# A nearest-centre smoothing and 1x1 convolution: the difference to the centre formed by DMA in place of VectorE

## The diff under test

`image` is kept with its sign turned: ScalarE's copy from PSUM now has the scale -1. Once a `near` buffer is free, a DMA of 512 KB, issued by SyncE, copies the block's -x^T from `image` to it (`spread`), within SBUF. The gathers wait for that copy instead of for TensorE, and add the centre rows onto what is there (`compute_op=ALU.add`), so that `near` holds the difference when they land. VectorE's `differences` and its semaphore go; `weigh` waits for the gathers themselves, and `move` subtracts `image` where it added it.

```diff
--- before.py
+++ after.py
@@ -93,6 +93,7 @@
         s_setup_pe = sem("s_setup_pe")
         s_load = [sem(f"s_load{n}") for n in range(2)]
         s_store = [sem(f"s_store{n}") for n in range(2)]
+        s_spread = [sem(f"s_spread{n}") for n in range(3)]
         s_near = [sem(f"s_near{n}") for n in range(3)]
         s_table = sem("s_table")
         s_sim = sem("s_sim")
@@ -109,7 +110,6 @@
         s_sum = sem("s_sum")
         s_count = sem("s_count")
         s_centre = sem("s_centre")
-        s_delta = sem("s_delta")
         s_dist = sem("s_dist")
         s_alpha = sem("s_alpha")
         s_moved = sem("s_moved")
@@ -151,12 +151,22 @@
                 sp.wait_ge(s_result, (h + 1) * OC)
                 sp.dma_start(out_v[b, :, :, p0:p0 + PIX], result[:, h % 2]).then_inc(s_store[h % 2], 16)
 
+            def spread(h):
+
+                wait(sp, s_back, KC * (h - 2))
+                sp.wait_ge(s_image, h + 1)
+                sp.dma_start(near[:, h % 3].rearrange("p t c -> p (t c)"),
+                             image[:, h % LAG].rearrange("p t c -> p (t c)")).then_inc(s_spread[h % 3], 16)
+
             load(0)
             load(1)
+            sp.wait_ge(s_setup_pe, KC + 1)
             for i in range(STEPS + 1):
                 g, h = i, i - LAG
                 if inside(h - 1):
                     store(h - 1)
+                if inside(h + 3):
+                    spread(h + 3)
                 if inside(g) and inside(g + 2):
                     load(g + 2)
                 if inside(g - 1) and g % BLOCKS == 0:
@@ -186,11 +196,12 @@
                 if h % BLOCKS == 0:
                     pool.wait_ge(s_table, 16 * (h // BLOCKS + 1))
                 pool.wait_ge(s_index, h + 1)
-                wait(pool, s_back, KC * (h - 2))
+                pool.wait_ge(s_spread[h % 3], 16 * (h // 3 + 1))
                 for t in range(T):
                     pool.indirect_dma_start(
                         near[:, h % 3, t, :], None, tables[h // BLOCKS % 2],
                         bass.IndirectOffsetOnAxis(ap=index[:, h % LAG, t:t + 1], axis=0),
+                        compute_op=ALU.add,
                     ).then_inc(s_near[h % 3], 16)
 
 
@@ -223,7 +234,7 @@
 
                 wait(act, s_moved, T * (g - LAG + 1))
                 act.wait_ge(s_xt, 2 * g + 2)
-                nc.scalar.activation(image[:, g % LAG], xt_ps[:, :, :], ACT.Copy).then_inc(s_image, 1)
+                nc.scalar.activation(image[:, g % LAG], xt_ps[:, :, :], ACT.Copy, scale=-1.0).then_inc(s_image, 1)
 
             def upper_x(g):
 
@@ -231,7 +242,7 @@
                 nc.scalar.activation(x_hi[:, g % 2, :, 0:C], xt_ps[:, :, :], ACT.Copy).then_inc(s_x_hi, 1)
 
             def weigh(h):
-                act.wait_ge(s_delta, h + 1)
+                act.wait_ge(s_near[h % 3], 16 * T * (h // 3 + 1))
 
                 wait(act, s_moved, T * (h - 1))
                 for t in range(T):
@@ -289,7 +300,7 @@
                 for t in range(T):
                     nc.vector.scalar_tensor_tensor(near[:, h % 3, t, :], near[:, h % 3, t, :],
                                                    alpha[:, h % 2, t:t + 1], image[:, h % LAG, t, :],
-                                                   ALU.mult, ALU.add).then_inc(s_moved, 1)
+                                                   ALU.mult, ALU.subtract).then_inc(s_moved, 1)
 
             def ties(g):
                 dve.wait_ge(s_sim, g + 1)
@@ -343,11 +354,6 @@
                 nc.vector.tensor_scalar(centre[:, :], sum_ps[:, 0:C], count[:, 1:2], None,
                                         ALU.mult).then_inc(s_centre, 1)
 
-            def differences(h):
-                dve.wait_ge(s_near[h % 3], 16 * T * (h // 3 + 1))
-                nc.vector.tensor_tensor(near[:, h % 3], near[:, h % 3], image[:, h % LAG],
-                                        ALU.subtract).then_inc(s_delta, 1)
-
             for i in range(STEPS):
                 g, h = i, i - LAG
                 if inside(h):
@@ -367,8 +373,6 @@
                     centres(g // BLOCKS - 1)
                 if inside(g):
                     lower_x(g)
-                if inside(h + 2):
-                    differences(h + 2)
 
 
         @block.tensor
```

## The computation

```python
sim = jnp.einsum('bchw,nc->bnhw', _l2_normalize(features, axis=1), _l2_normalize(centroids, axis=1))
idx = jnp.argmax(sim, axis=1)
mask = jax.nn.one_hot(idx, N, axis=1, dtype=features.dtype)
sum_x = jnp.einsum('bnhw,bchw->bnc', mask, features)
count = jnp.sum(mask, axis=(2, 3))[:, :, None]
cent = sum_x / jnp.maximum(count, 1.0)
delta = jnp.einsum('bnhw,bnc->bchw', mask, cent) - features
alpha = jnp.exp(-jnp.mean(jnp.square(delta), axis=1, keepdims=True))
x = features + alpha * delta
out = jnp.einsum('bchw,oc->bohw', x, fc_w[:, :, 0, 0]) + fc_b[None, :, None, None]
return jax.nn.relu(out)
```

## The kernel as it stood

| | |
|---|---|
| time, median of 3 runs | 4290.69 us (4288.76 to 4298.75) |
| the profiled execution: time; span in the profile | 4285.52 us; 4283.7 us |
| granted TensorE clock | 0.991 of full speed |
| busy, share of the span | PE (TensorE) 90%, DVE (VectorE) 88%, ACT (ScalarE) 72%, POOL (GpSimd) 53% |
| chain that ended last | DVE 61%, issue 14%, PE 10%, ACT 8%, DMA 3%, POOL 2% |
| `near` difference, L348, DVE | 512 instructions, 622.4 us, mean 1216 ns |
| gathers, L191, POOL | 2048 instructions, 2272.0 us, mean 1109 ns |
| DMA queues q1 (loads, stores); q0 (gathers) | 39.0%; 21.7% of 16 engines' span |

### One profiled run, no edit

One profiled execution on the slowest core, in us unless ns is written; L12 is line 12 of the kernel. 1 busy time (PEld: TensorE's weight loads), 2 busy tenths in 40 slices (PEclk: granted clock), 3 DMA queues, 4 the chain that ended last, 5 costly groups with the idle time before them and its releaser, 6 DMA issues.

```text
span 4283.7 us, 78442 instructions
## 1 busy us (share of the span) xinstructions
PE 3866.2 (90%) x26630; PEld 3489.8 (81%) x26630; DVE 3766.5 (88%) x7226; ACT 3069.8 (72%) x7689; POOL 2273.6 (53%) x2057
## 2 busy tenths in 40 slices
PE   8899999999999999999999999999999999999876
PEld 7788888888888888888888888888888888888755
DVE  7798898989989899898999989899898998989865
ACT  4577777777777777777777777777777777777766
POOL 0255555555555555555555555555555555555565
PEclk9999999999999999999999999999999999999989
DMA  4466666666666666666666666666666666666554
GB/s 117 146 199 193 193 198 193 195 190 198 195 193 198 193 198 194 193 197 190 196 196 197 195 194 195 192 200 195 194 196 192 199 195 191 195 194 195 182 162 153
DMA packets 379405, 812.18 MB, mean 190 GB/s; under 512 B 49712, under 2 KB 51328, under 8 KB 379008
## 3 DMA queue, kind: packets, MB, share of 16 engines
q1 hardware_dynamic: 280704, 538.59, 39.0%
q0 software_dynamic: 98304, 268.57, 21.7%
HBM read 537.22 MB, written 269.75 MB: 188 GB/s over the span
## 4 chain that ended last, share of the span: by engine, by line
DVE 61%; issue 14%; PE 10%; ACT 8%; DMA 3%; POOL 2%; DVEq 0%; ACTq 0%; POOLq 0%; SPq 0%
DVE near L290 19%; DVE x_lo L332 14%; DVE moved_lo L307 11%; PE back_ps L430 8%; DVE near L348 7%; ACT moved_hi L220 6%; DVE best_rank L317 4%; DVE tied L312 3%; POOL near L191 2%; DMA near<-centre_table,index 2%; DVE index L325 2%; PE xt_ps L405 1%; ACT x_hi L231 1%; DVE mask L323 1%; ACT image L226 1%
## 5 line engine op out<-in xcount | busy, mean ns | idle before, releaser
L191 POOL DMA_INDIRECT near<-centre_table,index x2048 | 2272.0, 1109 | 1989.1 <-PE back_ps L430 1198.2
L220 ACT ACTIVATE moved_hi<-back_ps 128x512 fp32r<-128x512 f32 x1024 | 558.3, 596 | 942.6 <-PE back_ps L430 942.5
L396 PEld LDWEIGHTS sim_ps<-class_t,stage 128*128 128x128 f32 x8192 | 994.9, 192 | 47.9 <-issue 7.5
L307 DVE TENSOR_TENSOR moved_lo<-back_ps,moved_hi 128x512 fp32r<-128x512 f32 x1024 | 701.4, 687 | 338.3 <-ACT moved_hi L220 338.0
L396 PE MATMUL sim_ps<-class_t,stage 128*128 128x80 f32 x8192 | 980.3, 273 | 7.1 <-DVE tied L300 5.6
L430 PE MATMUL back_ps<-ident,near 128*128 128x128 f32 x4096 | 565.4, 282 | 363.4 <-DVE near L290 363.4
L290 DVE SCALAR_TENSOR_TENSOR near<-near,alpha,image 128x256 f32<-128x256 f32 x2048 | 852.6, 477 | 1.0 <-ACT alpha L242 1.0
L441 PE MATMUL conv_ps<-moved_hi,w_hi 128*128 128x512 f32 x2048 | 819.9, 400 | 15.2 <-ACT moved_hi L220 15.0
L238 ACT ACTIVATE junk<-near 128x256 bf16<-128x256 f32 x2048 | 823.2, 414 | 3.6 <-DVE near L348 3.6
L441 PE MATMUL conv_ps<-moved_hi,w_lo 128*128 128x512 f32 x2048 | 818.7, 400 | 0.0
L430 PEld LDWEIGHTS back_ps<-ident,near 128*128 128x128 f32 x4096 | 443.7, 142 | 447.9 <-DVE near L290 447.2
(11 more groups left out here) (45 smaller groups left out, 3163.0 us busy)
## 6 DMA issues: line engine op xcount, KB each, us to landing
stage<-in_x_dram SPq DMA_DIRECT2D x512, 512.0 KB, 4.0
out_dram<-result SPq DMA_DIRECT2D x512, 512.0 KB
near<-centre_table,index POOLq DMA_INDIRECT x2048
centre_table<-centre SPq DMA_DIRECT2D x16, 80.0 KB, 1.6
near<-in_L_conv_fc_w_dram SPq DMA_DIRECT2D x1, 256.0 KB, 2.6
near<-in_L_conv_centroids_dram SPq DMA_DIRECT2D x1, 80.0 KB, 2.0
bias<-in_L_conv_fc_b_dram SPq DMA_DIRECT2D x1, 1.0 KB, 2.5
```

Source lines behind the costliest of these rows:

```text
L191: pool.indirect_dma_start(near[:, h % 3, t, :], None, tables[h // BLOCKS % 2], bass.IndirectOffsetOnAxis(ap=index[:, h % LAG, t:t + 1], ax ...
L220: nc.scalar.activation(moved_hi[:, k], back_ps[k][:, :], ACT.Copy).then_inc(s_moved_hi, 1)
L307: nc.vector.tensor_tensor(moved_lo[:, k], back_ps[k][:, :], moved_hi[:, k].bitcast(FP32), ALU.subtract).then_inc(s_moved_lo, 1)
L396: last = nc.tensor.matmul(sim_ps[:, t, :], stage[:, g % 2, k, t * P:(t + 1) * P], class_t[:, k, :], start=(k == 0), stop=(k == KC - 1))
```

## A guess before measuring

VectorE was taken to bound the 8.03 us step; without its 1.22 us difference, a loop through alpha holds about 7.6 us. 0.44 us x 477 steps = 210 us, so about 4,085 us; range 4,055 to 4,620 us.

## Timing with the edit

New time over old: 0.9609, so faster.

| | before | after |
|---|---|---|
| time, median | 4290.89 us | 4122.92 us (4120.15 to 4130.97) |
| ratio, 95% interval | | 0.9609 [0.9598, 0.9621] |
| span of the profiled execution | 4283.7 us | 4129.2 us |

The change makes the kernel 168 us faster. The profiled execution of after is the longest of its four.)

What follows compares the result with a forecast made beforehand.

Steps and rivals of the forecast that it cites:

- VectorE's pass set the step: VectorE, full step of 8.03 us: the 1.22 us difference stood right before the next move; removing it saves 0.44 us.
- it falls no lower than 7.6 us: Full step: move, turn back, ScalarE's copies and weighing, and alpha form a loop of about 7.6 us; TensorE needs almost 7.5.
- about 477 steps gain 0.44 us each, 210 us: Whole kernel: about 477 steps run with both halves filled, each 0.44 us shorter, 210 us in all.
- the last image costs what it did before: Last image: given no term of its own; the sum counted only about 477 steps with both halves filled.
- a gather might grow by up to 0.55 us without harm: GpSimd: it waited 2.67 us before the first of four gathers, so each may cost 0.55 us more.
- The way to slower: DMA engines: accumulating gathers take 3.6 us, not 1.8; the 8.4 us sum becomes the period, about 4,470 us; with milder forms four in ten.
- 1.6 had been estimated: DMA queues: the added copy moves as much as one load, about 1.6 us per step.

## Looking back

### Why the prediction was right, and which of its terms were off

The forecast was 4,085 us, 205 us faster; the kernel gained 168 us. The main cause is the one that was argued: VectorE was the limit of a full step, and a step fell from 8.03 to 7.59 us because its 1.22 us pass, which stood between the last input and the next move, went away.

- **That VectorE's pass set the step, and that 0.44 us of it were to be had: right.** With an idle pass of the same length put back on VectorE alone, which waits for nothing, the step was 8.03 us again, and the first 480 blocks took 3895.7 us against 3900.9 before the change and 3708.8 after. GpSimd was nearly full there as well, but the move waited for alpha in only 8 of some 345 steps.
- **That it falls no lower than 7.6 us, since alpha, the move, TensorE and ScalarE's copies form a loop: right as to the length.** Without the copy and with plain gathers, so with VectorE freed and nothing added, the step was 7.59 us as well. No run shortened the loop itself, so that it is this loop and not TensorE's own work is read from the trace and not shown by an experiment: in the changed kernel VectorE waits for alpha in 351 of 362 steps (0.34 and 0.59 us in the two shown). The two limits lie close together: with nothing added TensorE was busy in 2455 of 2500 us.
- **That about 477 steps gain 0.44 us each, 210 us: the steps gained it, the images did not.** The first 480 blocks gained 192 us. With plain gathers and no copy they gain 261 us (3639.6 us), since they then also lose nothing at the boundary of an image; the changed kernel gives up 69 us of that. The sum knew neither the 45 us that such losses took before the change nor the 67 us that they take after it, so that it comes near 192 us is in part luck. An accumulating gather takes 1.58 us on GpSimd, and 4 x (1.58 + 0.30) = 7.5 us leave nothing of the step, so what it waits for the copies (39.4 us in 2800) and for a new image's centres (28.1 us) is for the most part never made good. With the back half one block later, so that the centres are there in time, 45 of the 69 us came back.
- **That the last image costs what it did before: this term failed.** The sum had only full steps in it. The reserve of GpSimd (2.67 us before a step's first gather) was read in a step of 8 us; the last blocks have no front half and took 6.4 us each before (197.9 us for 31). There GpSimd's 7.5 us set the pace: 234.8 us, 37 us lost. By the two profiled executions the gain was 154.5 us, 55 us less than the sum's 210: these 37, and 18 in the blocks before. Plain gathers with the copy left in took 191.9 us there, accumulating gathers without the copy 231.4 us.
- **That a gather might grow by up to 0.55 us without harm: this term was too large.** The 0.55 us are a quarter of the 2.67 us that GpSimd waited, less the 0.44 us that the step loses. But the 2.67 us hold the 0.30 us of "issue" that stand before every gather and can't be used; without them it is (2.67 - 0.30 - 0.44) / 4 = 0.48 us. The mean gather grew from 1.11 to 1.58 us, by 0.47, and so took the whole reserve.
- **The way to slower, double the engines' time for an accumulating gather and so a DMA sum of 8.4 us as the period: the doubling came true, and the sum did not bind.** The gathers' queue rose from a share of 22.3% of a step of some 8 us (1.8 us) to 45.5% of one of some 7.7 us (3.5 us), and the two queues together reached 104%, 8.0 us a step. The median step was 7.59 us all the same, as with 65%. (The copy added 1.2 us a step to the other queue, where 1.6 had been estimated: 43.3% of 7.6 us without it, 58.4% of 7.7 us with it.) A share is the time that a queue's packets took; at 104% packets of the two queues must have overlapped, so their sum is no bound on the step.

### What to carry to other kernels

When work moves from the engine that sets the step to one with reserve, subtract from that reserve what the step itself will lose and the gap that the engine leaves before each of its instructions, and look at every stage with its own step length: the ends of a pipeline, where half of the work is missing, show first that the new engine is full. An engine that fills the step to the last tenth of a microsecond turns most of every wait, here above all the one at the start of each image, into lost time, and more buffers help only as far as its input is there. The best split was not all on one side: three quarters of the pixels by DMA, one quarter on VectorE's idle time, and the old way in the last image, with a fourth `near` buffer, took 4006.87 us against 4122.92 for all by DMA and 4290.9 for all on VectorE, both with three. What a fourth buffer alone would give the kernel before was not tried.

### What the runs showed of the hardware that was not expected

An accumulating gather of 128 rows of 1 KB costs GpSimd 0.6 us more than a plain one (1.58 us against 0.95) and makes three times the packets (294912 against 98304 for 2048 gathers). Full queues are not the reason: with a step stretched to 10.7 us and the DMA engines at 77% it still took 1.63 us, and a plain one beside the copy, with the engines at 82%, 0.97 us.

A plain gather grew from 0.95 to 1.60 us when it began while VectorE's difference ran. From the timeline of the kernel before, GpSimd and VectorE, a little after 2005 us:

```profile
2005.67 1.23 DVE L332 TENSOR_TENSOR x_lo<-xt_ps,x_hi 128x1024 fp32r<-128x1024 f32 x1
2005.98 0.96 POOL L191 DMA_INDIRECT near<-centre_table,index  x1 [0.30 <-issue]
2006.81 1.22 DVE L348 TENSOR_TENSOR near<-near,image 128x1024 f32<-128x1024 f32 x1
2007.24 1.60 POOL L191 DMA_INDIRECT near<-centre_table,index  x1 [0.30 <-issue]
```

from that of the kernel without difference, copy and accumulation:

```profile
2009.04 1.67 DVE L298 SCALAR_TENSOR_TENSOR near<-near,alpha,image 128x256 f32<-128x256 f32 x4 [0.60 <-ACT alpha L250]
2009.35 0.99 POOL L199 DMA_INDIRECT near<-centre_table,index  x1 [0.30 <-issue]
```

and from that of the changed kernel:

```profile
2003.61 0.49 DVE L334 TENSOR_TENSOR mask<-order,best_rank 128x320 fp32r<-128x320 bf16 x1
2003.78 1.73 POOL L201 DMA_INDIRECT near<-centre_table,index  x1 [0.30 <-issue]
```

The subtraction with one input in PSUM (L332) leaves the gather that begins beside it at 0.96 us. The difference with both inputs in SBUF, which had 0.79 us left when the gather of 2007.24 began, makes it 0.65 us longer. The move (L298) and the mask (L334) have both inputs in SBUF too, but are short: of the first of the move's four instructions, 0.48 us each, some 0.17 us were left, and the gather grew by 0.04 us; of the mask 0.32 us, and the accumulating gather grew from 1.54 to 1.73 us. So a gather that begins during such an instruction lasts longer by what is left of it, less some 0.13 us. Over the whole trace before the change, 490 of the 495 gathers that began during the difference grew so, the other 5 began in its last 0.15 us, and none of the 954 grew that began during L332 or L307, which have one input in PSUM. In the trace of the changed kernel 429 of 546 that began during the move, the mask or the other short pass of this kind (L323) grew; the rest began in its first 0.1 us or its last 0.16 us. A gather that began before the difference was not held (2005.98, 0.96 us).

Taking the difference away lowered the mean plain gather from 1109 to 949 ns, and an idle pass of the same kind raised the accumulating one from 1583 to 1685 ns. The Trainium skill says, on the page SBUF — State Buffer, section "Who interferes with whom", that a VectorE instruction with two SBUF inputs contends with a GpSimd instruction that reads SBUF, and that one with at most one SBUF input outside its two-port modes does not. The rows on L332, L348, L298 and L334 agree.
